# Four written-out engine orders of a two-layer transformer kernel, interleaved in another way

## The chip, the cores and the metric

The kernel runs on one core of one Trainium2 chip. The metric is the device time of one launch in microseconds (us). Three runs of the kernel before gave 624.07, 624.6 and 625.3 us, so its median is 624.6 us. The core has four engines that compute here: TensorE (PE, matrix products and transposes into PSUM), ScalarE (ACT), VectorE (DVE) and GpSimd (POOL). SyncE (SP) issues the transfers. Each engine works through its own queue in order, and the queues meet only at semaphores.

## The reference

Two post-layernorm layers over 8 batches of 256 tokens of 128 features, in float32:

```python
x = L0_attn_x                                   # 8 x 256 x 128
x = layernorm(x + attention0(x))                # 16 query heads of 64, 4 key/value heads, rotary q and k
x = layernorm(x + (quantised(x) @ quantised(weight).T + bias))      # blocks of 32, FP6 grid
x = layernorm(x + local(x) + repeat(global_(segment_means(x))))     # 8 heads in segments of 64, 4 heads over means
x = layernorm(x + max_prob * expert_mlp(x))     # 8 experts 128 -> 256 -> 128, each token takes its best one
```

The batches don't depend on each other. Within a batch each line depends on the one before it.

## The kernel before

One batch is 256 tokens, two tiles of 128 (TT). Its work is cut into named steps. The first attention has `X` (transpose the input), `K`, `V`, eight `Q` (one for each pair of heads), sixteen `S` (scores of one head), `max`, `exp`, `rsums` and `norm` (softmax), eight `Peven` and `Podd` (transposes of the probabilities), eight `O`. Steps that begin with `f_` are the output product and the quantised layer, steps that begin with `t_` are the second layer: the local and the global attention (`t_QK` to `t_Y3`), routing (`t_LG`, `t_route`, `t_1hot`) and the experts (`t_up`, `t_hid`, `t_down`, `t_moe`). `w` steps prepare weights and are issued for batch 0 alone.

A q pair c goes through five steps on four engines: `Q.c` on PE into the one PSUM tile pQ, `qrt.c` on DVE (line 1178, times cosine and sine), `qrope.c` on POOL (line 534), `qhi.c` on ACT (line 918, the rounded part) and `qlo.c` on DVE (line 1185, the rest). `Q.c+1` waits for `qrt.c`, because both use pQ. After `S.c` come `max.c` (DVE, line 1194), `exp.c` (ACT, line 929), then for each pair `rsums` (DVE, line 1201), `norm` (POOL, line 539), and the transposes with their copies `PTeven` and `PTodd` (ACT, line 937). `O.c` is copied by `oT.c` (ACT, line 943). The key side has `krt` (DVE, line 1161), `krope` (POOL, line 528), `khi` (ACT, line 910) and `klo` (DVE, line 1171).

The order of the work is written out by hand: PE_ORDER, ACT_ORDER, DVE_ORDER and POOL_ORDER list the steps of one turn. A turn works at up to three batches at once: a step without a mark belongs to the newest batch, one with ' to the batch before, one with '' to the one before that. `sweep` runs ten turns for eight batches and leaves out the steps of batches that don't exist. Nothing moves a step in its queue, so a step that waits holds everything listed behind it. Two more steps matter in what follows. `t_stats.2` (DVE, lines 1110 to 1126) asks POOL for a reciprocal root (line 507), and `t_norm.2` (line 1140) waits for it; the same holds of `f_stats`/`f_norm` and `t_stats.3`/`t_norm.3`. `t_means` (line 1237) and `t_kL` (line 1242) build the operands of the local attention.

Of the kernel before, what the change touches and what calls it, by code (L numbers as in the profile page):

```python
# [1343 lines left out]
```

## Time and profile before

| | |
|---|---|
| median of 3 runs | 624.6 us |
| the profiled execution | 625.12 us |
| its span on the core | 623.2 us |
| PE busy | 537.5 us, 86% |
| DVE busy | 481.5 us, 77% |
| ACT busy | 380.4 us, 61% |
| POOL busy | 233.4 us, 37% |
| chain that ended last | PE 32%, DVE 29%, issue 27%, ACT 6%, POOL 4% |
| granted TensorE clock, mean | 0.963 |

The first number says how long the launch took. The span runs from the first to the last instruction, and 1.9 us of the profiled execution lie outside it. The busy shares are averages over a filling stretch, the steady turns and a draining stretch. PE's busy time counts matrix products that overlap in the array, so a full row doesn't say that the array has nothing left to give. The chain is the line of work that ended last, followed back from the end.

### The profile page before, as it was taken

To read this page: it belongs to the slowest core of one execution; us is meant where nothing else is said; L and a number is where in the kernel's file an instruction comes from. 1 tells how busy PE (TensorE), PEld (TensorE's weight loads), DVE (VectorE), ACT (ScalarE), POOL (GpSimd) and SP (SyncE) were. 2 spreads that over 40 slices of the span, in tenths; PEclk is the share of its full clock that TensorE was granted. 3 is DMA by queue.
4 is the path that set the end of the run, shared out by engine and by line. 5 is a ranking of instruction groups with operands and counts; after the bars stand their busy time and mean duration, and the time that the engine had idled before them with its cause. 6 is when DMAs were issued, how large, how long until landed. Compare 5 with 4: busy or idle time off the path is not lost.

```text
span 623.2 us, 13051 instructions
## 1 busy us (share of the span) xinstructions
PE 537.5 (86%) x3978; PEld 434.6 (70%) x3978; DVE 481.5 (77%) x1175; ACT 380.4 (61%) x1085; POOL 233.4 (37%) x220
## 2 busy tenths in 40 slices
PE   2677767999989998999999998999899999897576
PEld 1665555679768885778767885788677876685464
DVE  3696999969997799868996899769996899645311
ACT  3579436874777476955777377755786477721221
POOL 2354345443535145333544254424433353411000
PEclk9999959999999999999999999999999999998659
DMA  6500000000000000000000000000000000000000
GB/s 171 165 2 1 18 1 2 1 19 1 8 2 18 3 0 8 0 17 0 8 0 17 0 0 8 0 17 0 8 0 8 0 9 1 2 1 9 1 0 8
DMA packets 12347, 8.37 MB, mean 13 GB/s; under 512 B 1014, under 2 KB 11420, under 8 KB 12316
## 3 DMA queue, kind: packets, MB, share of 16 engines
q1 hardware_dynamic: 12316, 7.99, 4.5%
q8 instruction: 16, 0.26, 0.2%
q14 instruction: 15, 0.12, 0.1%
HBM read 6.94 MB, written 1.05 MB: 13 GB/s over the span
## 4 chain that ended last, share of the span: by engine, by line
PE 32%; DVE 29%; issue 27%; ACT 6%; POOL 4%; DVEq 1%; DMA 1%; SPq 0%; POOLq 0%; ACTq 0%
DVE qs L1185 6%; PE pO L690 5%; PE pP L676 5%; PE pS L662 4%; DVE qrt L1178 3%; DVE negmax L1194 3%; PE pS L663 3%; ACT khi L910 2%; PE pT L841 2%; ACT probs L929 2%; PE pT L745 2%; DVE xa L1140 1%; DVE klo L1171 1%; PE pT L776 1%; PE pQ L590 1%
## 5 line engine op out<-in xcount | busy, mean ns | idle before, releaser
L539 POOL TENSOR_TENSOR probs<-probs,rsums 128x1024 f32<-128x1024 f32 x64 | 121.3, 1895 | 77.6 <-DVE rsums L1201 77.4
L929 ACT ACTIVATE probs<-pS,negmax 128x256 f32<-128x256 f32 x256 | 119.6, 478 | 28.3 <-DVE negmax L1194 26.9
L1185 DVE TENSOR_TENSOR qs<-qrope,qs 64x256 fp32r<-64x256 f32 x128 | 95.5, 746 | 7.1 <-ACT qs L918 2.5
L662 PE MATMUL pS<-khi,qs 128*128 128x256 f32 x256 | 78.6, 329 | 21.3 <-DVE qs L1185 16.5
L534 POOL TENSOR_TENSOR qrope<-qrt 128x256 f32<-128x256 f32 x64 | 48.2, 754 | 126.4 <-DVE qrt L1178 126.3
L1194 DVE TENSOR_REDUCE negmax<-pS 128x2 f32<-128x512 f32 x128 | 85.2, 681 | 6.1 <-PE pS L663 3.9
L937 ACT ACTIVATE probsT<-pP 128x512 f32<-128x512 f32 x128 | 76.9, 601 | 16.1 <-PE pP L676 13.6
L1003 ACT ACTIVATE hid<-pT 128x512 f32<-128x512 f32 x64 | 38.3, 599 | 75.1 <-PE pT L832 75.1
L676 PE MATMUL pP<-cst,probs 128*128 128x128 f32 x512 | 79.1, 277 | 3.6 <-ACT probsT L937 2.7
L918 ACT ACTIVATE qs<-qrope 64x256 fp32r<-64x256 f32 x128 | 52.9, 413 | 35.3 <-POOL qrope L534 33.1
L662 PEld LDWEIGHTS pS<-khi,qs 128*128 128x128 f32 x256 | 50.7, 198 | 33.6 <-issue 26.4
L507 POOL TENSOR_TENSOR rstd<-var,epow 128x2 f32<-128x2 f32 x32 | 22.4, 699 | 136.2 <-DVE var L1124 136.2
L676 PEld LDWEIGHTS pP<-cst,probs 128*128 128x128 f32 x512 | 57.5, 141 | 22.2 <-issue 21.1
L690 PE MATMUL pO<-probsT,V 128*64 128x256 f32 x512 | 69.0, 390 | 1.5 <-ACT oT L943 1.2
L663 PE MATMUL pS<-klo,qs 128*128 128x256 f32 x256 | 69.0, 292 | 0.0
L841 PE MATMUL pT<-hid,w 128*128 128x256 f32 x256 | 66.4, 383 | 0.0
L590 PE MATMUL pQ<-xT_hi,wq_hi 128*128 128x256 f32 x128 | 42.4, 331 | 14.2 <-DVE qrt L1178 13.2
L929 ACT ACTIVATION_READ_ACCUMULATOR probs<-pS,negmax 128x1 f32 x256 | 53.1, 207 | 0.0
L663 PEld LDWEIGHTS pS<-klo,qs 128*128 128x128 f32 x256 | 51.2, 200 | 0.3
L1178 DVE TENSOR_TENSOR qrt<-pQ,cst 128x512 f32<-128x512 f32 x64 | 44.0, 688 | 5.1 <-PE pQ L592 2.1
L690 PEld LDWEIGHTS pO<-probsT,V 128*64 128x64 f32 x512 | 31.7, 136 | 23.0 <-issue 11.2
L841 PEld LDWEIGHTS pT<-hid,w 128*128 128x128 f32 x256 | 44.3, 191 | 4.0 <-ACT hid L1003 0.5
(201 smaller groups left out, 1184.4 us busy)
## 6 DMA issues: line engine op xcount, KB each, us to landing
x_in<-in_L_attn_x SPq DMA_DIRECT2D x8, 128.0 KB, 2.3
w<-in_L_ffn_W SPq DMA_DIRECT2D x1, 1024.0 KB
x_res<-in_L_attn_x SPq DMA_DIRECT2D x8, 128.0 KB, 2.0
out<-fin SPq DMA_DIRECT2D x8, 128.0 KB, 1.8
wq<-in_L_attn_Wq SPq DMA_DIRECT2D x1, 512.0 KB, 4.5
wo<-in_L_attn_Wo SPq DMA_DIRECT2D x1, 512.0 KB
wkv<-in_L_attn_Wkv SPq DMA_DIRECT2D x1, 256.0 KB, 3.3
cst<-in_constants SPq DMA_DIRECT2D x1, 256.0 KB, 3.5
```

The lines of the kernel that those rows point to most:

```text
L539: g.tensor_tensor(probs[:, c % 2], probs[:, c % 2], rsums[:, c % 2, :].unsqueeze(2).to_broadcast([P, 2 * TT, N]), ALU.mult).then_inc(probs ...
L662: mm(o, q, khi[:, kv, :], start=True, stop=False)
L663: last = mm(o, q, klo[:, kv, :], start=False, stop=True)
L676: last = tr(pP[:, kt * N + t * P:kt * N + (t + 1) * P], probs[:, c % 2, h * TT + t, kt * P:(kt + 1) * P], ident)
L690: last = mm(pO[h * DH:(h + 1) * DH, 0:N], V[:, kt, kv * DH:(kv + 1) * DH], probsT[:, c % 2, h, kt * N:(kt + 1) * N], start=(kt == 0), stop ...
L841: last = mm(o, w2[:, c, j, :], hid[:, c % 2, j, :], start=False, stop=(c == E - 1 and j == HC - 1))
L918: s.activation(qs[h * DH:(h + 1) * DH, c % 2, h, :], qrope[h * DH:(h + 1) * DH, c % 2, :], ACT.Copy).then_inc(qhi_ready, 1)
L929: s.activation(probs[:, pair % 2, k, :], pS[:, h, t * N:(t + 1) * N], ACT.Exp, bias=negmax[:, pair % 2, k:k + 1], accum_out=psums[:, pair ...
L937: s.activation(probsT[:, c % 2, h, :], pP[:], ACT.Copy).then_inc((pTeven_ready, pTodd_ready)[h], 1)
L1178: v.tensor_tensor(qrt[:, c % 2, :], pQ[:].rearrange("p a c -> p (a c)"), cossin, ALU.mult).then_inc(qrt_ready, 1)
L1185: v.tensor_tensor(qs[(1 - h) * DH:(2 - h) * DH, c % 2, h, :], qrope[h * DH:(h + 1) * DH, c % 2, :], qs[h * DH:(h + 1) * DH, c % 2, h, :], ...
L1194: v.tensor_reduce(negmax[:, pair % 2, h * TT:(h + 1) * TT], pS[:, h, :].rearrange("p (t k) -> p t k", k=N), AX.X, ALU.max, negate=True).th ...
```

## The change

Only the four order strings differ. No step is added or removed, no wait, no tile and no instruction is altered: each engine has the same steps in the same number. What differs is the place of steps in their queues, and where the turn is cut: the new turn begins some steps after the place where the old one had put X.0, so that many steps lose one mark. With the marks counted from the same batch, these moves are left:

- PE: Q.0, Q.1 and Q.2 are listed one to three steps of other work earlier (Q.0 right behind t_Y3, Q.2 ahead of f_Wo.0), K.0 and K.1 too. S.0 and S.1 come together behind t_up.2. X.0 comes behind Podd.3 of the batch before and no longer ahead of its Peven.3.
- DVE: krt.0 stands ahead of qlo.7', krt.1 and qrt.0 ahead of t_stats.2''. qlo.0 and qrt.2 stand ahead of f_stats.0', max.0 and max.1 ahead of f_norm.0', qrt.4 to qrt.6 one or two steps earlier. qlo.2 follows rsums.0 directly, and rsums.5 with t_sG moves behind xTlo.0.
- ACT: khi.0 stands ahead of oT.7', qhi.0 behind t_hid.0'', t_expL.1 ahead of PTeven.3.
- POOL: krope.0 follows t_stats.2 directly, f_res.0' comes behind qrope.0, and f_norm.1' behind norm.3.
- The w steps move with them: PE's w.0 comes in the first turn behind S.3, DVE's w.5 to w.8 and w.1 come in one row behind qrt.0.

```diff
@@ -85,35 +85,34 @@
 PE_ORDER = """
-    V.0' S.6' t_x2T.0'' Peven.1' Q.5' S.7' w.0' w.1' t_QK.0'' O.0' Podd.1' Q.6' S.8' Peven.2' t_V.0'' S.9'
-    w.2' w.3' Q.7' Podd.2' t_SL.1'' O.1' X.0 Peven.3' S.10' S.11' w.4' w.5' t_SL.0'' Podd.3' O.2' t_Gp.0''
-    S.12' Peven.4' O.3' t_SG.0'' S.13' w.6' w.7' Podd.4' t_PL.0'' K.0 S.14' Peven.5' t_OL.0'' S.15' w.8' w.9'
-    Podd.5' t_oLT.0'' O.4' Peven.6' t_Y3.0'' O.5' Podd.6' K.1 Peven.7' O.6' t_x3T.0'' Podd.7' Q.0 t_LG.0''
-    O.7' f_Wo.0' t_1hot.0'' f_Wo.1' t_up.0'' Q.1 t_up.1'' t_down.0'' t_up.2'' t_down.1'' t_up.3'' S.0
-    t_down.2'' S.1 t_up.4'' Q.2 t_down.3'' t_up.5'' f_xdT.0' t_down.4'' S.2 S.3 t_up.6'' Q.3 t_down.5'' f_F.0'
-    t_up.7'' S.4 t_down.6'' S.5 t_down.7'' Peven.0 t_moe.0'' Q.4 Podd.0
+    O.2' Peven.3' S.10' S.11' Podd.3' X.0 t_Gp.0'' w.6' w.7' Peven.4' S.12' O.3' t_SG.0'' K.0 Podd.4' S.13' t_PL.0''
+    K.1 S.14' Peven.5' w.8' t_OL.0'' S.15' Podd.5' t_oLT.0'' O.4' w.9' Peven.6' t_Y3.0'' Q.0 Podd.6' O.5' Peven.7'
+    O.6' t_x3T.0'' Podd.7' Q.1 t_LG.0'' O.7' Q.2 t_1hot.0'' f_Wo.0' t_up.0'' f_Wo.1' t_up.1'' t_down.0'' t_up.2''
+    S.0 S.1 Q.3 t_down.1'' t_up.3'' t_down.2'' t_up.4'' S.2 t_down.3'' t_up.5'' t_down.4'' S.3 f_xdT.0' t_up.6'' w.0
+    f_F.0' Q.4 t_down.5'' t_up.7'' t_down.6'' t_down.7'' w.1 S.4 S.5 t_moe.0'' w.2 Peven.0 V.0 Q.5 t_x2T.0' Podd.0
+    S.6 t_QK.0' Peven.1 S.7 Q.6 Podd.1 O.0 w.3 t_V.0' Peven.2 S.8 S.9 w.4 w.5 Q.7 Podd.2 O.1 t_SL.1' t_SL.0'
 """
 ACT_ORDER = """
-    PTodd.0' exp.5' t_x2Tsb.0'' Vsb.0' qhi.4' PTeven.1' exp.6' oT.0' PTodd.1' t_qL.0'' exp.7' w.0' w.1' qhi.5'
-    PTeven.2' exp.8' qhi.6' PTodd.2' exp.9' w.10' w.2' w.3' xT.0 PTeven.3' oT.1' t_expL.1'' qhi.7' exp.10'
-    PTodd.3' oT.2' exp.11' w.11' w.4' w.5' PTeven.4' t_expL.0'' exp.12' PTodd.4' t_expG.0'' t_pLT.0''
-    t_pLT1.0'' oT.3' exp.13' w.12' w.6' w.7' PTeven.5' exp.14' PTodd.5' t_oLTsb.0'' t_oGT.0'' exp.15' w.13'
-    w.8' w.9' oT.4' PTeven.6' oT.5' PTodd.6' PTeven.7' oT.6' t_x3Tsb.0'' PTodd.7' t_lexp.0'' oT.7' khi.0
-    t_1hotsb.0'' qhi.0 t_hid.0'' t_hid.1'' t_hid.2'' t_hid.3'' t_hid.4'' qhi.1 exp.0 exp.1 t_hid.5''
-    f_xdTsb.0' qhi.2 exp.2 t_hid.6'' exp.3 t_hid.7'' qhi.3 t_moeT.0'' PTeven.0 exp.4
+    Vsb.0' w.10' PTeven.1' qhi.5' t_qL.0'' PTodd.1' exp.6' exp.7' w.2' w.3' PTeven.2' oT.0' w.11' PTodd.2' exp.8'
+    oT.1' exp.9' qhi.6' w.4' t_expL.1'' PTeven.3' w.5' t_expL.0'' PTodd.3' exp.10' oT.2' w.12' w.6' qhi.7' xT.0
+    PTeven.4' exp.11' exp.12' PTodd.4' w.7' oT.3' t_expG.0'' t_pLT.0'' t_pLT1.0'' exp.13' PTeven.5' exp.14' PTodd.5'
+    exp.15' t_oLTsb.0'' w.13' t_oGT.0'' oT.4' PTeven.6' PTodd.6' w.8' oT.5' PTeven.7' w.9' oT.6' t_x3Tsb.0''
+    PTodd.7' khi.0 oT.7' t_lexp.0'' t_1hotsb.0'' t_hid.0'' qhi.0 t_hid.1'' qhi.1 t_hid.2'' exp.0 t_hid.3'' exp.1
+    t_hid.4'' t_hid.5'' qhi.2 f_xdTsb.0' exp.2 exp.3 w.0 t_hid.6'' qhi.3 w.1 t_hid.7'' t_moeT.0'' qhi.4 PTeven.0
+    exp.4 t_x2Tsb.0' PTodd.0 exp.5
 """
 DVE_ORDER = """
-    rsums.2' t_means.0'' qrt.5' max.7' w.0' qlo.4' t_kL.0'' qrt.6' rsums.3' max.8' max.9' qlo.5' qrt.7'
-    t_vL.0'' t_sL.1'' rsums.4' max.10' max.11' qlo.6' t_sL.0'' t_G.0'' max.12' rsums.5' t_sG.0'' xTlo.0 qlo.7'
-    max.13' t_softG.0'' max.14' rsums.6' t_oL.0'' max.15' rsums.7' krt.0 w.5' t_stats.2'' w.6' t_norm.2''
-    krt.1 w.7' t_x3lo.0'' w.8' t_route.0'' qrt.0 w.1' t_route.1'' klo.0 w.9' f_stats.0' f_norm.0' f_quant.0'
-    qlo.0 f_quant.1' qrt.1 f_quant.2' max.0 max.1 qlo.1 qrt.2 rsums.0 max.2 max.3 qlo.2 qrt.3 f_stats.1' max.4
-    rsums.1 max.5 qlo.3 f_norm.1' w.2' w.3' t_stats.3'' qrt.4 max.6 w.4' t_norm.3''
+    max.10' max.11' qlo.6' t_G.0'' max.12' xTlo.0 rsums.5' t_sG.0'' krt.0 qlo.7' max.13' max.14' t_softG.0''
+    t_oL.0'' rsums.6' max.15' rsums.7' krt.1 qrt.0 w.5' w.6' w.7' w.8' w.1' t_stats.2'' t_norm.2'' t_x3lo.0'' qrt.1
+    w.9' t_route.0'' t_route.1'' klo.0 qlo.0 qrt.2 f_stats.0' max.0 max.1 f_norm.0' f_quant.0' qlo.1 f_quant.1'
+    f_quant.2' qrt.3 max.2 max.3 rsums.0 qlo.2 f_stats.1' qrt.4 rsums.1 qlo.3 max.4 f_norm.1' t_stats.3'' max.5
+    qrt.5 w.2' w.3' max.6 qlo.4 rsums.2 max.7 qrt.6 w.4' t_norm.3'' t_means.0' t_kL.0' w.0 max.8 rsums.3 t_vL.0'
+    qrt.7 max.9 qlo.5 rsums.4 t_sL.1' t_sL.0'
 """
 POOL_ORDER = """
-    f_norm.1'' qrope.4' norm.2' qrope.5' qrope.6' norm.3' w.0' qrope.7' norm.4' norm.5' norm.6' norm.7'
-    t_stats.2'' f_res.0' krope.0 qrope.0 f_stats.0' f_norm.0' f_z.0' qrope.1 f_xd.0' qrope.2 norm.0 qrope.3
-    f_stats.1' norm.1 t_stats.3''
+    krope.0 w.0' qrope.0 f_res.0' qrope.1 qrope.2 f_stats.0' f_norm.0' f_z.0' f_xd.0' qrope.3 norm.0 qrope.4
+    f_stats.1' norm.1 qrope.5 t_stats.3'' norm.2 norm.3 f_norm.1' qrope.6 qrope.7 norm.4 norm.5 norm.6 norm.7
+    t_stats.2'
 """
```

## Rows read from the trace of the kernel before

**Rows 1.** The page's first part: busy time of each engine.
```profile
PE 537.5 (86%) x3978; PEld 434.6 (70%) x3978; DVE 481.5 (77%) x1175; ACT 380.4 (61%) x1085; POOL 233.4 (37%) x220
```

**Rows 2.** Busy time by stretch: start:end, length, engines, granted clock, DMA share, GB/s.
```profile
0.00:75.90 75.90, 49.97 (x328) 40.34 (x328) 51.88 (x100) 47.94 (x138) 29.19 (x32) 1.00 0.26 73
75.90:142.11 66.21, 53.84 (x404) 43.00 (x405) 57.84 (x133) 42.05 (x125) 29.04 (x25) 0.90 0.02 5
346.31:414.67 68.36, 64.07 (x499) 52.28 (x498) 58.46 (x143) 46.40 (x134) 28.45 (x26) 1.00 0.02 6
549.85:623.20 73.35, 52.72 (x303) 41.02 (x301) 26.08 (x99) 16.14 (x32) 6.14 (x9) 0.78 0.01 4
```

**Rows 3.** Timeline of PE: start, duration, instruction, idle before. X.0 twice, S.0 of batch 1.
```profile
316.87 0.44 PE L607 MATMUL pQ<-cst,x_in 128*128 128x128 f32 x2 [0.92 <-DVE qrt L1178]
...
385.24 0.44 PE L607 MATMUL pQ<-cst,x_in 128*128 128x128 f32 x2 [0.91 <-DVE qrt L1178]
...
80.59 0.55 PE L662 MATMUL pS<-khi,qs 128*128 128x256 f32 x1 [5.40 <-DVE qs L1185]
```

**Rows 4.** Waits of DVE, 346.31 to 380.3 (first row), then 325.33 to 346.31.
```profile
DVE xa L1140 <- POOL rstd L507: 1.2, 1, 1.2
...
DVE rsums L1201 <- ACT probs L929: 1.9, 1, 1.9
...
DVE klo L1171 <- ACT khi L910: 1.2, 1, 1.2
...
DVE xa L1140 <- POOL rstd L507: 0.8, 1, 0.8
```

**Rows 5.** Timeline of DVE: the marks that cut a turn.
```profile
105.64 2.35 DVE L1242 SCALAR_TENSOR_TENSOR kL<-pT,bias_cols,cst 128x2048 f32<-128x2048 f32 x1
...
324.90 0.42 DVE L1152 TENSOR_TENSOR xT_lo<-pQ,xT_hi 128x256 fp32r<-128x256 f32 x1
...
346.31 0.42 DVE L1110 TENSOR_TENSOR y<-pF,xb 128x256 f32<-128x256 f32 x1
...
380.30 0.68 DVE L1178 TENSOR_TENSOR qrt<-pQ,cst 128x512 f32<-128x512 f32 x1
```

**Rows 6.** Timeline of DVE and POOL: the same DVE steps alone and beside POOL.
```profile
358.31 0.87 DVE L1185 TENSOR_TENSOR qs<-qrope,qs 64x256 fp32r<-64x256 f32 x2
...
382.27 2.19 DVE L1185 TENSOR_TENSOR qs<-qrope,qs 64x256 fp32r<-64x256 f32 x2
...
381.84 1.90 POOL L539 TENSOR_TENSOR probs<-probs,rsums 128x1024 f32<-128x1024 f32 x1
...
374.12 1.66 DVE L1237 TENSOR_SCALAR means<-segsum 128x16 f32<-128x16 f32 x1
...
373.86 1.89 POOL L539 TENSOR_TENSOR probs<-probs,rsums 128x1024 f32<-128x1024 f32 x1 [0.25 <-DVE rsums L1201]
...
571.28 0.17 DVE L1237 TENSOR_SCALAR means<-segsum 128x16 f32<-128x16 f32 x1
...
336.07 0.93 DVE L1140 TENSOR_SCALAR xa<-y,mean,rstd 128x128 f32<-128x128 f32 x2 [0.81 <-POOL rstd L507]
...
335.93 0.73 POOL L514 TENSOR_TENSOR xb<-x_res,bo_bc 128x256 f32<-128x256 f32 x1
337.75 1.29 POOL L528 TENSOR_TENSOR krope<-krt 128x512 f32<-128x512 f32 x1 [1.10 <-DVE krt L1161]
```

**Rows 7.** The page's costliest groups: mean duration of a qrt and of a max.
```profile
L1178 DVE TENSOR_TENSOR qrt<-pQ,cst 128x512 f32<-128x512 f32 x64 | 44.0, 688 | 5.1 <-PE pQ L592 2.1
...
L1194 DVE TENSOR_REDUCE negmax<-pS 128x2 f32<-128x512 f32 x128 | 85.2, 681 | 6.1 <-PE pS L663 3.9
```

**Rows 8.** Timeline of ACT: oT.7 and khi.0 at the end of an attention.
```profile
340.46 0.38 ACT L943 ACTIVATE oT<-pO 128x256 f32<-128x256 f32 x1 [0.18 <-PE pO L690]
340.74 2.57 ACT L910 ACTIVATE khi<-krope 64x512 fp32r<-64x512 f32 x4
```

**Rows 9.** Busy time by stretch: two microseconds in which no transfer begins.
```profile
28.00:30.00 2.00, 2.00 (x11) 1.98 (x10) 1.63 (x3) 1.67 (x6) 2.00 (x2) 1.00 0.00 0
```

## The prediction

> **What bounds the kernel now.** I read four views, in this order. The page's first part [rows 1] names two busy engines, PE and DVE, and settles nothing, since a steady turn and the two ends are mixed in it. The busy time by stretch [rows 2] separates them. A steady turn (third row) lasts 68.36 us, PE is busy in 64.07 and DVE in 58.46 of them. PE therefore idles 4.3 us a turn; that is what a perfect order could win, some 4.3 x 6 = 26 us. The last stretch, 73 us, is the serial tail of the last batch: no new batch is there to be interleaved with it, so the change finds nothing to move there. The timeline of PE [rows 3] shows what PE waits for where it does wait: at X.0 it stood 0.92 us behind DVE's qrt.7, turn for turn, 385.24 - 316.87 = 68.37 us apart. The waits of DVE [rows 4] then show that DVE hardly ever waits between 346.31 and 380.30 (one wait of 1.2 us), and waits often between 325.33 and 346.31. So a turn is a DVE run and then a latency chain through all four engines. I cut it at three marks of DVE [rows 5]: A, from the start of f_stats.0 to the end of t_kL, 380.30 - 346.31 = 34.0 us; B, from there to the end of the next xTlo, 324.90 + 0.42 + 68.37 - 380.30 = 13.4 us; C, from xTlo to the next f_stats.0, 346.31 - 325.32 = 21.0 us. Together 68.4 us.
>
> One thing inflates the DVE run [rows 6]. A qlo alone takes 0.87 us; beside a norm of POOL it took 2.19, and it ended 0.73 us after that norm (384.46 against 383.74). The tiny means step takes 0.17 us alone and 1.66 beside a norm, and t_norm.2 took 0.93 beside POOL's f_res. A DVE instruction that reads two SBUF tensors, or that copies SBUF to SBUF, stands still until the POOL instruction has ended; those that read PSUM don't (qrt and max keep their 0.69 and 0.68 us [rows 7]). So I charge a meeting as "ends with the POOL step, plus what was left".
>
> **The change part by part.** I walked the new queues from mark to mark, each step at the spacing that the trace shows for it, each start at the latest of its waits.
>
> A, the DVE run. qlo.0 leaves it (0.87) and one qrt net, two out of A and one in (a step costs 0.61 from start to start, 0.08 less than it lasts): -1.5. The wait of 1.2 us for the root [rows 4] gets max.0 and max.1 as cover, but S.0 stands behind t_up.2 and comes about 0.65 us late: -0.5. Meetings with POOL: before, the excess over the lone durations is 4.7 us (four qlo 2.35, means 1.5, t_norm.3 0.44, a quantise step 0.42). In the new order qlo.2 follows rsums.0 directly and norm.0 starts on top of it, excess 1.55; qlo.3 meets qrope.4, 0.55; f_norm.1 meets norm.1, 0.8; t_norm.3 meets norm.2, 0.5; means is free; small ones 0.4: together 3.8, so -0.9. Four short stalls of 0.1 to 0.2 us at changes of chain go: -0.5. A falls by 3.4, to 30.6 us.
>
> B. One qrt and the pair rsums.5, t_sG leave: -1.05. qlo.5 now meets two short POOL steps (f_norm.1, qrope.6) and not norm.3, and qlo.6 meets none: -1.3. New cost: t_expL.1 stands ahead of PTeven.3 on ACT, and it waits for t_sL.1; Podd.3 and X.0 on PE, exp.10, S.12 and at last max.12 and xTlo wait behind it. On DVE 0.4 us of this shows. B falls by 1.95, to 11.4 us. X.0 moves behind Podd.3; qrt.7 is by then done for 4 us, so its wait of 0.92 us goes, and Podd.3's wait of about 1 us stands in its place.
>
> C, the chain. What left A and B is here: rsums.5, t_sG, qrt.1, qlo.0, qrt.2: +2.5. rsums.5 stands behind xTlo and waits for exp.11: +0.95, less 0.6 at rsums.7, whose wait was 1.9 [rows 4]. qrt.0 stands ahead of t_stats.2 and waits for Q.0, which PE issues only behind t_Y3: +1.7; behind it are queued t_stats.2, t_norm.2 and through them PE's x3T. krope.0 now follows the root on POOL, starts with t_norm.2 and lasts 1.29 us [rows 6] where f_res had lasted 0.73: +0.6. On ACT khi.0 (2.57 us) stands ahead of oT.7 (0.38) [rows 8]; f_Wo.0 waits for oT.7, though Q.2 fills most of that. The wait of klo for khi shrinks from 1.2 to 0.2 us: -1.0. But qhi.0 stands behind t_hid.0, which needs t_up.0, which needs all of this; so qlo.0 waits 1.3 us with qrt.2 and f_stats.0 behind it: +1.3. Small terms +0.05. C rises by 5.5, to 26.5 us.
>
> Sum of a turn: -3.4 - 1.95 + 5.5 = +0.15 us. From t_kL of batch 0 to t_kL of batch 6 there are six turns: +0.9 us.
>
> Filling. In the first turn klo starts behind qrt.1 (one qrt later), and PE's w.0 comes behind S.3 at about 28 us; it needs the weights, and from 28 us on no transfer begins [rows 9], so it costs 0 to 0.5 us. The rest of batch 0's attention comes out 1 us ahead and gives it back in the row of w steps behind qrt.0. S.0 of batch 1 stood 5.40 us behind qlo.0 [rows 3]; now qlo.0 and qrt.2 come ahead of f_stats.0, which starts 1.4 us later (77.3 for 75.9). From there to t_kL's start the 29.7 us (105.64 - 75.90 [rows 5]) lose the same 3.2 as A without kL's end: 77.3 + 26.5 = 103.8 for 105.64. Filling: -1.7 us. Draining: khi, krope and Q are absent there, the rest keeps its order: 0, bounds -0.5 to +0.5. SP: x_in is fetched after X.0, over 40 us before it is needed, x_res after f_res.0: both hidden.
>
> The profiled execution's own 625.12 us give 625.12 + 0.9 - 1.7 = 624.3. The median of the runs lies 0.5 below the profiled one: 623.8 us.
>
> Beside this stands a rule of the Trainium skill ("SBUF — State Buffer", section "SBUF: two separate sides"): VectorE and GpSimd share one pair of SBUF ports as an exclusive lock, whichever instruction starts first holds it to its end, and the other fully blocks. The rows agree for DVE blocked by POOL. By the rule a qlo.2 that starts just ahead of norm.0 would push that norm back by its own first half, an estimated 0.3 us a turn more than I charged, and the sum would be 625.6.
>
> **The rivals.** First, slower: the heads of the queues in C decide. q and k steps (qrt.0, krope.0, khi.0) stand ahead of steps on the only chain that PE's f_Wo and t_up hang on, and my walk assumes that each arrives just in time. If Q.0 comes a step later, t_stats.2, x3T, PTodd.7, khi.0, oT.7, f_Wo.0, t_hid.0, qhi.0 and qlo.0 move with it one for one. Price 1.5 us a turn (28.0 for C): 623.8 + 6 x 1.5 = 633. It decides from C = 26.7 on. For it speaks that C holds every long wait of DVE already now [rows 4] and that four steps are put at its heads; against it, that Q.0 needs no more than krt.1 and a free PE, and that a step of PE there lasts 1 us at most.
>
> Second, faster: the DVE run is the true bound, and the meetings with POOL mostly don't happen, because DVE gets in ahead (qlo.2, f_norm.1, t_norm.3 excess 2.9 us of my 3.8). With 1.8 us a turn less: 623.8 - 6 x 1.8 = 613. PE bounds this at 64.07 us a turn [rows 2], 4.3 below now, so there is room. Against it: norm.0 follows rsums.0 within 0.1 us.
>
> Third, the change doesn't do what it says: the steps that lose a mark are a rotation of the same endless list, and if the moves that are left weigh nothing, the time stays 624.6.
>
> **How the numbers follow.** Forecast (gains in A and B, given back in C, 619 to 629) 0.45; slower rival 0.27; faster rival 0.23; nothing moves 0.05. A measurement of this kernel tells from no change what is over about 0.2%, 1.25 us. The forecast itself splits 0.18 faster, 0.16 same, 0.11 slower, since a turn's error of 0.8 us makes 5 us. With the rivals: faster 0.42, same 0.20, slower 0.38. The range of 612 to 634 reaches to both rivals' times; the bounds of the meetings (0 to 3.8 us a turn) and of C lie mostly within it. The likeliest case's own range is 619 to 629.
>
> **What would show it.** Right: the turn, X.0 to X.0, 68 to 69 us; f_stats.0 to the end of t_kL 30 to 31.5; xTlo to f_stats.0 26 to 27.5; t_norm.2 over 1.3 us long; PE waiting 1 to 2 us ahead of x3T and about 1 us ahead of Podd.3 for PTeven.3; no wait at X.0. Wrong: qlo.2 at 0.9 us, a turn under 67.5 or over 69.5, or a drain that differs by over 1 us. What would make it wrong is one missed wait in the chain: each counts six times.

## The result, and the profile after

| | before | changed |
|---|---|---|
| median of four runs each | 624.95 us | 644.59 us |
| lowest and highest | 624.07, 627.4 | 641.8, 646.62 |
| profiled execution | 625.12 us | 641.8 us |
| its mean granted clock | 0.963 | 0.937 |

The change makes the kernel slower, by a ratio of 1.0305, with a 95% interval of 1.0256 to 1.0354. The forecast was 623.8 us with a range of 612 to 634; the time lies 10.6 us above the upper end. Timed a second time with the experiments below, the changed kernel took 644.86 us (1.0287, 1.0249 to 1.0325). Its four runs spread over 4.8 us, and by and large those with a lower granted clock are the longer ones: 641.8 us at 0.937, 644.78 at 0.935, 644.4 at 0.932, 646.62 at 0.925. That spread is the first hint of what the prediction left out.

The line numbers of the changed kernel are one lower than before (L1177 is the qrt line that was L1178). First the page's busy times and its clock row, to be held against [rows 1]:

```profile
PE 538.7 (84%) x3978; PEld 444.2 (69%) x3978; DVE 476.0 (74%) x1175; ACT 380.1 (59%) x1085; POOL 237.6 (37%) x220
...
PEclk9989868889999999889999999899979999998659
```

DVE is busy for 5.5 us less than in [rows 1], and the kernel is 16.5 us longer: DVE was relieved, as meant, and waits instead. The clock row is below 9 tenths in several slices in the middle, where nothing of the kind is in the steady turns of [rows 2].

Busy time by stretch, cut at each f_stats.0 as in [rows 2] (start:end, length, PE, PEld, DVE, ACT, POOL, then granted clock, DMA share, GB/s):

```profile
0.00:81.30 81.30, 53.80 (x336) 43.49 (x337) 55.78 (x104) 48.73 (x140) 31.41 (x34) 0.96 0.24 68
81.30:150.43 69.13, 56.04 (x416) 46.49 (x415) 56.71 (x134) 41.55 (x124) 27.90 (x24) 0.85 0.02 5
150.43:219.27 68.84, 62.39 (x498) 52.27 (x497) 57.51 (x143) 46.11 (x134) 29.11 (x26) 1.00 0.02 7
219.27:290.56 71.29, 64.83 (x498) 54.25 (x497) 57.46 (x144) 46.58 (x134) 29.14 (x26) 0.95 0.02 6
290.56:360.29 69.73, 62.44 (x498) 52.16 (x497) 57.95 (x143) 46.19 (x134) 29.13 (x26) 1.00 0.02 6
360.29:432.07 71.78, 65.00 (x498) 54.18 (x497) 57.32 (x143) 46.33 (x134) 29.14 (x26) 0.95 0.02 5
568.13:639.70 71.57, 51.43 (x295) 39.92 (x293) 25.76 (x99) 15.64 (x31) 6.13 (x9) 0.77 0.01 4
```

Read the length beside the clock. A turn at clock 1.00 lasts 69.7 us (68.4 before; the first steady turn, 68.84, stands against 67.2 before); one at 0.95 lasts 71.3 to 71.8, with the same instructions in it. So two things were added to a steady turn: about 1.3 us that every turn has, and about 2 us that only turns have in which TensorE ran for a while at half clock. The third is the filling: f_stats.0 of batch 0 starts at 81.30, not at 75.90.

What PE waits for, 220 to 500 us (us in total, times, longest):

```profile
PE pT L584 <- DVE xa L1139: 8.1, 4, 2.0
PE pP L675 <- POOL probs L538: 7.5, 4, 1.9
PE pT L584 <- DVE y L1216: 6.6, 4, 1.7
```

Three waits, once a turn each, where the longest PE wait of a turn had been the 0.92 us at X.0 [rows 3]: ahead of x3T 2.0 us, ahead of Podd.3 1.9, ahead of x2T 1.7. They stand in the turns at full clock as well.

The same matmuls of O.3 in a turn at full clock (190.94) and in one where the clock fell (261.13), with the wait that came before, and the clock of two stretches:

```profile
190.94 1.08 PE L689 MATMUL pO<-probsT,V 128*64 128x256 f32 x8
...
257.55 0.63 PE L675 MATMUL pP<-cst,probs 128*128 128x128 f32 x4 [1.87 <-POOL probs L538]
...
261.13 1.80 PE L689 MATMUL pO<-probsT,V 128*64 128x256 f32 x8
...
190.00:194.00 4.00, 3.56 (x29) 2.84 (x29) 2.70 (x11) 3.92 (x15) 0.61 (x1) 1.00 0.00 0
259.30:262.60 3.30, 3.21 (x16) 1.92 (x14) 2.26 (x7) 3.22 (x12) 0.00 (x0) 0.50 0.00 0
```

Some 2 us behind the end of PE's wait of 1.87 us the clock is at 0.50 (1.2 GHz for 2.4), and O.3 takes 1.80 us for 1.08. The second place in the same turn is behind x3T's wait of 2.03 us. From 150 to 504 us, five steady turns, PE has ten waits of 1.87 to 2.03 us, two in each turn. The clock fell within 2 us of the end of four of them (at 259, 280, 399 and 471 us), and not behind the other six, nor behind the four waits of 1.66 us ahead of x2T.

The spans of the two profiled executions differ by 16.5 us. By the cuts of the prediction:

| | before | changed | difference | forecast |
|---|---|---|---|---|
| to the end of t_kL of batch 0 | 108.0 | 110.9 | +2.9 | -1.7 |
| six turns | 409.1 | 423.9 | +14.9 | +0.9 |
| from there to the end | 106.1 | 104.9 | -1.2 | 0 |

### The profile page after: what moved, and what is told of

Read it like the earlier page. It is cut to its first block, busy times and chain, and to the rows that moved or that the text cites. A ratio compares the mean times of both kernels' runs of the same rounds, so it can differ in the third digit from the quotient of the medians.

```text
span 639.7 us, 13056 instructions
## 1 busy us (share of the span) xinstructions
PE 538.7 (84%) x3978; PEld 444.2 (69%) x3978; DVE 476.0 (74%) x1175; ACT 380.1 (59%) x1085; POOL 237.6 (37%) x220
## 4 chain that ended last, share of the span: by engine, by line
DVE 34%; issue 25%; PE 25%; POOL 8%; ACT 6%; DVEq 1%; DMA 1%; SPq 0%; POOLq 0%; ACTq 0%
DVE qs L1184 8%; POOL probs L538 6%; DVE negmax L1193 4%; PE pF L704 4%; DVE xa L1139 3%; PE pP L675 3%; ACT probs L928 2%; PE pQ L589 2%; DVE qrt L1177 2%; PE pS L661 2%; PE pO L689 2%; PE pS L662 1%; DVE kL L1241 1%; ACT khi L909 1%; POOL rstd L506 1%
## 5 line engine op out<-in xcount | busy, mean ns | idle before, releaser
L538 POOL TENSOR_TENSOR probs<-probs,rsums 128x1024 f32<-128x1024 f32 x64 | 123.2, 1925 | 123.7 <-DVE rsums L1200 123.7
L928 ACT ACTIVATE probs<-pS,negmax 128x256 f32<-128x256 f32 x256 | 118.3, 473 | 27.3 <-DVE negmax L1193 25.7
L533 POOL TENSOR_TENSOR qrope<-qrt 128x256 f32<-128x256 f32 x64 | 50.5, 790 | 126.5 <-DVE qrt L1177 123.1
L1193 DVE TENSOR_REDUCE negmax<-pS 128x2 f32<-128x512 f32 x128 | 85.1, 683 | 16.5 <-PE pS L662 16.4
L1184 DVE TENSOR_TENSOR qs<-qrope,qs 64x256 fp32r<-64x256 f32 x128 | 86.9, 679 | 11.2 <-ACT qs L917 6.6
L675 PE MATMUL pP<-cst,probs 128*128 128x128 f32 x512 | 82.1, 284 | 14.2 <-POOL probs L538 12.9
L675 PEld LDWEIGHTS pP<-cst,probs 128*128 128x128 f32 x512 | 59.3, 144 | 29.6 <-POOL probs L538 17.8
L689 PE MATMUL pO<-probsT,V 128*64 128x256 f32 x512 | 73.0, 408 | 1.3 <-ACT oT L942 0.9
L506 POOL TENSOR_TENSOR rstd<-var,epow 128x2 f32<-128x2 f32 x32 | 24.8, 774 | 89.5 <-DVE var L1123 89.5
L1177 DVE TENSOR_TENSOR qrt<-pQ,cst 128x512 f32<-128x512 f32 x64 | 44.1, 689 | 18.3 <-PE pQ L591 16.5
L662 PEld LDWEIGHTS pS<-klo,qs 128*128 128x128 f32 x256 | 51.9, 203 | 0.3
L689 PEld LDWEIGHTS pO<-probsT,V 128*64 128x64 f32 x512 | 33.4, 143 | 23.7 <-issue 11.4
```

Source lines behind the costliest of these rows:

```text
L538: g.tensor_tensor(probs[:, c % 2], probs[:, c % 2], rsums[:, c % 2, :].unsqueeze(2).to_broadcast([P, 2 * TT, N]), ALU.mult).then_inc(probs ...
L662: last = mm(o, q, klo[:, kv, :], start=False, stop=True)
L675: last = tr(pP[:, kt * N + t * P:kt * N + (t + 1) * P], probs[:, c % 2, h * TT + t, kt * P:(kt + 1) * P], ident)
L689: last = mm(pO[h * DH:(h + 1) * DH, 0:N], V[:, kt, kv * DH:(kv + 1) * DH], probsT[:, c % 2, h, kt * N:(kt + 1) * N], start=(kt == 0), stop ...
L928: s.activation(probs[:, pair % 2, k, :], pS[:, h, t * N:(t + 1) * N], ACT.Exp, bias=negmax[:, pair % 2, k:k + 1], accum_out=psums[:, pair ...
L1177: v.tensor_tensor(qrt[:, c % 2, :], pQ[:].rearrange("p a c -> p (a c)"), cossin, ALU.mult).then_inc(qrt_ready, 1)
```

## The experiments

Each is the changed kernel with the edit named, unless it says otherwise. Ratios are against the kernel before, run on the same chip. "Unthrottled turn" is a steady turn at clock 1.00, and a "throttled stretch" is one at 0.50.

**PE kept busy in two of its waits.** Nine matmuls whose result nobody reads, issued ahead of the waits of Podd.3 and x3T. They write into a second half that pF gets for them; the lines that widen pF are left out below.

```
+            def keep_busy():
+                for _ in range(9):
+                    mm(pF[:, 2 * D:4 * D], wq_hi[:, 0, 0:P], wq_hi[:, 0, 0:N], start=True, stop=True)
...
+                        if c == 3:
+                            keep_busy()
                         pe.wait_ge(pTeven_ready, n(b, PAIRS, c + 1))
...
                 if kind == "t_x3T":
+                    keep_busy()
                     pe.wait_ge(xa_ready[1], n(b, 2 * TT, TT))
```

> The changed kernel with PE kept at work in its two longest waits of a turn: nine matmuls of 128x256 (about 1.45 us at full clock) whose result nobody reads, ahead of Podd.3's wait for PTeven.3 and ahead of x3T's wait. Both waits last 1.9 to 2.0 us in the changed kernel, so the work fits inside. Theory clock: the half-clock stretches that come behind these waits in three of six steady turns cost 2 to 2.5 us each (turns of 71.3 to 71.8 us against 68.9 and 69.7 without one); they go, and the time falls by 5 to 9 us, to 636 to 640, all steady turns between 68.8 and 69.8 us. Theory waits alone: the turns differ by something else than the clock, the time stays at 642 to 647 even where the granted clock stays at 1.0. If the nine matmuls don't fit: slower by up to 1 us a turn, 650.

Measured 637.72 us, 1.021 (1.0192 to 1.0228), as the theory of the clock said, and the four runs now within 0.41 us of each other. The steady turns:

```profile
152.81:221.62 68.81, 64.73 (x516) 54.47 (x515) 57.54 (x144) 46.11 (x134) 29.15 (x26) 1.00 0.03 7
221.62:291.32 69.70, 64.84 (x516) 54.40 (x515) 58.04 (x144) 46.16 (x134) 29.18 (x26) 1.00 0.02 6
291.32:361.02 69.70, 64.83 (x516) 54.37 (x515) 57.97 (x144) 46.16 (x134) 29.16 (x26) 1.00 0.02 6
361.02:430.69 69.67, 64.81 (x516) 54.36 (x515) 57.96 (x144) 46.16 (x134) 29.16 (x26) 1.00 0.02 6
```

PE has 18 matmuls more in every turn, and each turn is as long as the unthrottled ones were, 69.7 us. The order of the steps is untouched. t_kL of batch 0 and of batch 6, in the changed kernel and in this run:

```profile
108.52 2.35 DVE L1241 SCALAR_TENSOR_TENSOR kL<-pT,bias_cols,cst 128x2048 f32<-128x2048 f32 x1
...
532.46 2.35 DVE L1241 SCALAR_TENSOR_TENSOR kL<-pT,bias_cols,cst 128x2048 f32<-128x2048 f32 x1
...
112.32 2.34 DVE L1248 SCALAR_TENSOR_TENSOR kL<-pT,bias_cols,cst 128x2048 f32<-128x2048 f32 x1
...
529.02 2.35 DVE L1248 SCALAR_TENSOR_TENSOR kL<-pT,bias_cols,cst 128x2048 f32<-128x2048 f32 x1
```

The six turns take 416.7 us for 423.9, and 409.1 before the change. So 7.2 of their 14.9 us were the clock's, and 7.6 are left at full clock. The 6.9 us between the medians, 644.59 and 637.72, are a balance of that gain and of what the matmuls cost elsewhere: in this execution t_kL of batch 0 ends 3.8 us later. Of these, 1.6 us lie ahead of the first xTlo, which starts at 9.8 to 11.5 us in the executions of all runs; the other 2.2 lie behind it, where the added matmuls are issued too and the clock falls all the same. The other 12.8 us to the kernel before remain, and 637.72 is still 3.7 us above the range of the forecast.

**The changed kernel again**, to see whether the half-clock stretches are bound to places.

> The changed kernel as it is, timed beside the others of this call. If the half-clock stretches fall where they fall by small offsets of time, its runs spread over some 5 us (641 to 647 so far) and its profile shows stretches at other turns than the first one did, while turns without one are again 68.9 (batch 1) and 69.7 us. Rival: the stretches belong to fixed places of the program (259, 280, 399, 471 us) and come back there, with the same turns long.

The first reading failed: they begin at 260, 280, 400 and 472 us, within 1 us of where they were, the same turns are long (71.3, 71.8), and two more came at 495 us, in a turn that now takes 74.1, and at 547. Each lies behind one of the two long waits. Most of it repeats from run to run; the spread of the times (641.78 to 645.22) fits a stretch more or less.

**One DVE step back: qrt.0 behind t_stats.2.** (`krt.1 qrt.0 ... t_stats.2'' t_norm.2''` becomes `krt.1 ... t_stats.2'' qrt.0 t_norm.2''`.)

> The changed kernel with one step of DVE moved back: qrt.0 behind t_stats.2 in place of ahead of it. Theory queue head: t_stats.2 no longer stands behind the wait of 1.7 us for Q.0 and starts 1.4 us sooner after rsums.7, qrt.0 fills the 0.81 us for the root, and x3T with all behind it comes 1.4 us sooner: seven turns, -10 us, with PE's wait ahead of x3T down from 2.0 to about 0.6 us and fewer half-clock stretches (-2 to -6 more): 628 to 635. Rival: the Y3 product, krope.0 or khi.0 is late next and takes the wait over: 642 to 646, t_norm.2 at the same distance from xTlo.

636.83 us, 1.0196 (1.0176 to 1.0217): -7.8 us, 1.8 above the theory's range, with a throttled stretch still in each steady turn. All five begin behind Podd.3's wait of 1.9 us and none behind x3T's, which is now short.

```profile
204.16 0.42 DVE L1109 TENSOR_TENSOR y<-pT,xb 128x256 f32<-128x256 f32 x1 [1.04 <-PE pT L793]
...
205.79 0.69 DVE L1177 TENSOR_TENSOR qrt<-pQ,cst 128x512 f32<-128x512 f32 x1
```

t_stats.2 no longer stands behind the 1.68 us for Q.0, but it meets a wait of 1.04 us of its own, for the Y3 product. PE's wait ahead of x3T fell from 2.03 to 0.81 us, and C from 27.15 at full clock to 26.3 with a stretch in it. So the move gave at least 0.85 of the 1.4 us a turn, and 1.04 went into the wait for Y3.

**One POOL step: krope.0 ahead of the root.** (`krope.0 t_stats.2'' w.0' qrope.0` at the head of POOL's order.)

> The changed kernel with one step of POOL moved: krope.0 ahead of t_stats.2's root in place of behind it. Theory: t_norm.2 on DVE lasts 1.88 us because it stands still for all of krope.0 (1.26 us); beside qrope.0 (0.73 us) it lasts about 0.93 to 0.97 as before the change, x3T and with it f_Wo come 0.9 us sooner, PE's wait ahead of x3T falls from 2.0 to 1.1 us: -0.9 us a turn, and fewer half-clock stretches: 633 to 638, turns without such a stretch 68.8 us. Rival: krope.0 isn't what holds t_norm.2, or f_stats.0 has another thing to wait for: turns stay at 69.7 and the time at 642 to 646.

634.12 us, 1.0127 (1.0099 to 1.0156), the largest gain of a single move; the theory's range held, its turn of 68.8 us did not.

```profile
208.69 1.34 DVE L1138 TENSOR_SCALAR xa<-y,mean,rstd 128x128 f32<-128x128 f32 x2 [0.88 <-POOL rstd L505]
...
208.54 0.72 POOL L532 TENSOR_TENSOR qrope<-qrt 128x256 f32<-128x256 f32 x1
209.22 0.72 POOL L512 TENSOR_TENSOR xb<-x_res,bo_bc 128x256 f32<-128x256 f32 x1
```

t_norm.2 falls from 1.88 to 1.34 us, not to 0.93: its second instruction now meets f_res.0, which follows qrope.0 without a gap. That is half a microsecond a turn, and the one unthrottled turn measures 69.2. The rest of the 10 us is put down to the clock: its four runs are 638.9 us at 0.945, 635.1 at 0.953, 633.13 and 631.92 at 0.955.

**qlo.2 behind f_stats.1 on DVE.**

> The changed kernel with qlo.2 on DVE moved behind f_stats.1. Theory meeting: qlo.2 lasts 2.46 us because norm.0 on POOL starts on top of it, f_stats.1 isn't held by POOL; in the other order qlo.2 takes 1.0 to 1.3 and A falls by 1.0 us in the steady turns and by 1.4 in the filling, where PE has 1.7 us of waiting at x2T to give: 634 to 640. Rival: PE is without any wait from t_stats.2 to x2T, so S.4 and exp.4 set max.4 and the gain stops there: A falls by under 0.4 us, 641 to 646.

635.64 us, 1.0161 (1.0135 to 1.0186). The step in the changed kernel, and in this one:

```profile
231.46 2.46 DVE L1184 TENSOR_TENSOR qs<-qrope,qs 64x256 fp32r<-64x256 f32 x2
...
305.51 0.55 DVE L1116 TENSOR_TENSOR gap<-stats 128x2 f32<-128x2 f32 x1
...
306.56 0.87 DVE L1184 TENSOR_TENSOR qs<-qrope,qs 64x256 fp32r<-64x256 f32 x2
```

The time is in the theory's range and qlo.2 is back at 0.87 us. 0.39 us of norm.0 now fall on the tiny gap step of f_stats.1 (0.55 for 0.16) and 0.46 on a wait for the product f_F. A falls from 31.0 to 30.2 us and an unthrottled turn to 69.0.

**f_norm.1 and qrope.6 ahead of norm.3 on POOL.**

> The changed kernel with two short steps of POOL, f_norm.1 and qrope.6, moved into the 3.9 us in which POOL waits ahead of norm.3. Theory meeting: qlo.5 lasts 1.70 us for 0.87 because it stands still for f_norm.1 and qrope.6; now only qrope.7 can meet it: 0.9 to 1.4 us, and as DVE runs without a wait from f_stats.0 to max.12, B falls by as much (11.6 to about 11.1 in a turn without a half-clock stretch): 638 to 643. Rival: norm.3 comes later in its place, Podd.3 and exp.10 with it, and max.12 waits: B stays, 642 to 646.

638.43 us, 1.0208 (1.0177 to 1.0239). qlo.5 falls to 0.87 us, and B from 11.6 to 10.95. But t_norm.3 of the batch before now meets the moved steps (1.65 us for 1.22), and A rises from 31.0 to 31.5:

```profile
318.75 1.65 DVE L1139 TENSOR_SCALAR fin<-y,mean,rstd 128x128 f32<-128x128 f32 x2
...
326.09 0.87 DVE L1184 TENSOR_TENSOR qs<-qrope,qs 64x256 fp32r<-64x256 f32 x2
```

Net 0.1 us in an unthrottled turn (69.6). A meeting that is moved is not a meeting that is gone; the rest of the 6 us is put down to the clock again (0.940 to 0.948 for 0.925 to 0.937).

**t_expL.1 behind PTeven.3 on ACT.**

> The changed kernel with one step of ACT moved: t_expL.1 behind PTeven.3 in place of ahead of it. Theory: PE's wait of 1.9 us at Podd.3 is that step, which waits for t_sL.1 on DVE; Podd.3 comes 1.4 us sooner, the wait shrinks to under 0.6 us, S.12, max.12 and xTlo come 0.4 to 0.8 us sooner (B from 12.1 to about 11.5 us) and the half-clock stretch behind the wait goes: 636 to 641. Rival: DVE sets B and the wait on PE is slack: B stays, time 643 to 646; then only the clock can move it.

643.13 us, 1.0293 (1.0274 to 1.0312): no difference from the changed kernel can be told.

```profile
404.04 0.63 PE L675 MATMUL pP<-cst,probs 128*128 128x128 f32 x4 [0.45 <-ACT probsT L936]
...
406.79 0.63 PE L675 MATMUL pP<-cst,probs 128*128 128x128 f32 x4 [1.24 <-ACT probsT L936]
```

The wait of 1.87 at Podd.3 became 0.45 there and 1.24 at Peven.4, behind t_expL.0, which waits for the next product of the same DVE run. The throttled stretches did not go with the long wait: in three steady turns (at 192, 264 and 336 us) the clock fell within 1.2 us of the end of that wait of 1.24 us. The page had named POOL as the releaser of that wait; norm.4 happened to end at 257.41, in the same instant as PTeven.3 at 257.40, and this run shows that it was ACT. In an unthrottled turn B is 11.5 us for 11.6: it is set by DVE, so PE's wait there is worth nothing but its clock, as the rival said.

**f_stats.0 ahead of qlo.0 and qrt.2 on DVE.**

> The changed kernel with one step of DVE moved back: f_stats.0 ahead of qlo.0 and qrt.2. Theory: qlo.0 waits 1.0 to 1.3 us for qhi.0, which stands behind t_hid.0 on ACT, and f_stats.0 with the whole DVE run is queued behind that wait; moved ahead it fills the wait, and qlo.0 and qrt.2 fill the 0.67 us for f_stats.0's root: -1.0 to -1.6 us a turn, 633 to 638. Rival: S.0 comes late in its place, since qlo.0 ends 1.5 us later and max.0 waits for it: the gain is given back at max.0, 643 to 646.

648.72 us, 1.0408 (1.0368 to 1.0449), slower than the changed kernel:

```profile
293.48 0.42 DVE L1109 TENSOR_TENSOR y<-pF,xb 128x256 f32<-128x256 f32 x1 [1.55 <-PE pF L704]
```

f_stats.0 waits 1.55 us itself, for f_Wo.1, and now qlo.0 and qrt.2 stand behind that wait. Neither theory had this wait: the step that was to fill a wait had one of its own.

**qhi.0 ahead of t_hid.0 on ACT.**

> The changed kernel with one step of ACT moved: qhi.0 ahead of t_hid.0. Theory: qlo.0's wait of 1.04 us on DVE is qhi.0 behind t_hid.0 behind t_up.0, and f_stats.0 is queued behind it; f_Wo.1 ends 1.1 us ahead of f_stats.0's present start, so f_stats.0 comes 1.0 us sooner and a steady turn without a half-clock stretch is 68.7 us for 69.7: 634 to 640. Rival: the product f_Wo.1 (or S.0) is as late, as it was with f_stats.0 moved alone: at most 0.3 us a turn, 640 to 645.

642.91 us, 1.0291 (1.0268 to 1.0314). f_stats.0 does come 1.0 us sooner (C 26.15 for 27.15), A is 1.0 longer (32.0), and an unthrottled turn is 69.75 as before:

```profile
290.74 0.42 DVE L1109 TENSOR_TENSOR y<-pF,xb 128x256 f32<-128x256 f32 x1
...
294.00 0.69 DVE L1193 TENSOR_REDUCE negmax<-pS 128x2 f32<-128x512 f32 x1 [1.65 <-PE pS L662]
```

max.0 waits 1.65 us for S.0, for 0.66 in the changed kernel: the 1.0 us went from one wait into the next, as the rival said.

**The same, with S.0 and S.1 ahead of t_up.1 on PE.** (`f_Wo.1' S.0 S.1 t_up.1'' t_down.0'' t_up.2'' Q.3`.)

> The changed kernel with qhi.0 ahead of t_hid.0 on ACT, and on PE S.0 and S.1 ahead of t_up.1, t_down.0 and t_up.2. Moving qhi.0 alone brought f_stats.0 1.0 us forward and left max.0 waiting 1.65 us for S.0 where it had waited 0.66. Theory: S.0's place behind t_up.2 was next in line; both together give 1.0 us of DVE's time, a turn without a half-clock stretch of 68.7 to 68.9 us for 69.7, and 633 to 639. Rival: PE is without a gap from x3T to x2T, so what S.0 wins the experts' products lose, and x2T or S.2 waits: 69.3 to 69.7, 640 to 645.

637.85 us, 1.018 (1.0119 to 1.0241). max.0 follows f_stats.0 without a wait, an unthrottled turn is 69.0 us (69.7): 0.7 of the 1.0 us. S.0 and S.1 moved alone were not run, so how much of it needs both moves is open.

**The filling: the row of one-time w steps behind qrt.1, and max.4 ahead of qlo.3.**

> The changed kernel with the row of one-time weight steps w.5 to w.8 and w.1 on DVE (7.2 us) moved behind qrt.1; it is executed in the filling alone. Theory: PE's wait of 3.4 us ahead of Q.2 is qrt.1 behind that row, and f_Wo.0 and f_Wo.1 are queued behind Q.2; they come about 3 us sooner and f_stats.0's wait of 1.2 us goes: f_stats.0 of batch 0 at 80.1 for 81.3, steady turns unchanged, 642 to 644. Rival: no effect, since the row lies in DVE's run either way and f_stats.0 waits for something else: 81.3, 644 to 645.

642.31 us, 1.0265 (1.0241 to 1.0288). Counted from the first xTlo, f_Wo.0 of batch 0 did start sooner (65.6 for 67.0 us), but klo and qlo.0 now stand behind the row, and S.0 waits 3.45 us for them; f_stats.0 comes at 73.8, for 71.5. Of the two places tried for the row, neither takes its 7.2 us off DVE's path. The theory fell, and the small difference in time lies within the spread.

> The changed kernel with max.4 ahead of qlo.3 on DVE, as it was before the change. Theory for the filling: max.4 of batch 0 comes 4.5 us later after xTlo than before the change because qlo.2 and qlo.3 (2.45 and 3.00 us beside norm.0 and norm.1) stand ahead of it; the swap brings max.4 2.9 us forward, exp.4, Peven and with them the end of batch 0's attention by 0.5 to 2 us: rsums.7 at 53 to 54.4 us after xTlo for 54.9 to 55.9. Steady turns unchanged within 0.3 us: 640 to 644. Rival: the filling's attention is set later, at max.8 and S.8, and the 2.9 us are absorbed there: rsums.7 unchanged.

646.74 us, 1.0318 (1.0277 to 1.036). Counted from the first xTlo, max.4 comes 2.5 us sooner (23.4 for 25.9), and 0.9 us of it are left at rsums.7 (54.0 for 54.9; before the change 51.9). Steady turns, which should not have moved, grew to 71.2 us and two of them to over 72 (A 31.7, and two throttled stretches in each turn, one behind x3T's wait and one behind x2T's, which had grown from 1.66 to 2.0 us); the time, above the 640 to 644 of the theory, can't be told from the changed kernel's. So the order around qlo.3 explains 0.9 of the 3.0 us that batch 0's attention lost; the other 2.1 stay open. The clock is not in them: the run with qhi.0 ahead of t_hid.0 has it at 1.00 up to that rsums.7, and the same 54.9 us.

**The moves together.** First qrt.0, krope.0, qlo.2 and the w row as above, with t_expL.1 and t_expL.0 behind PTodd.3; then with the row back and qhi.0 ahead of t_hid.0.

> The changed kernel with five moves at once: qrt.0 behind t_stats.2, krope.0 ahead of the root, qlo.2 behind f_stats.1, the row of w steps behind qrt.1, and t_expL.1 and t_expL.0 behind PTodd.3. Theory: the first two together take away all of PE's wait ahead of x3T (2.0 us a turn), so that PE is bound from K.0 to x2T without a gap, the third takes 1 us of the wait at x2T, and with no wait over 1 us left the clock stays up: turns of 66.7 to 67.7 us and 612 to 622 us in all, below the kernel before. Rival: the gains overlap, because PE's order behind x3T (Q.1, O.7, Q.2, f_Wo.0, t_up.0, f_Wo.1) sets f_stats.0: turns of 68.5 or more, 628 to 636.

> The combination of before (qrt.0 behind t_stats.2, krope.0 ahead of the root, qlo.2 behind f_stats.1, t_expL.1 and t_expL.0 behind PTodd.3) with the row of w steps back at its place, and qhi.0 ahead of t_hid.0. Theory: in the combination f_stats.0 waited 1.04 us through qlo.0 and now doesn't; PE has the time, with 0.8 us of waiting left at x3T and 1.5 at S.12: turns of 66.5 to 67.5 us for 67.5 to 68.6, 616 to 620. Rival: PE's order from x3T to f_Wo.1, which has no gap, sets f_stats.0: 622 to 626.

624.52 us, 0.9992 (0.9975 to 1.0009), and 624.77 us, 1.0002 (0.9982 to 1.0022): both level with the kernel before. The first lies between its theory's range and its rival's, the second in its rival's. Their unthrottled turns are 67.5 to 67.6 us, and each has a throttled stretch that costs 1.1 us in three steady turns, at S.12, where PE waits 1.5 us for qlo.6. qhi.0 gave nothing here either, for the reason seen above.

Then with f_norm.1 and qrope.6 ahead of norm.3, and six idle matmuls ahead of the waits of S.12; and last with S.0 and S.1 ahead of t_up.1.

> As the combination with qhi.0 ahead of t_hid.0, and two things more: POOL's f_norm.1 and qrope.6 ahead of norm.3 (qlo.5 no longer meets them), and six matmuls of 128x256 that nobody reads in PE's wait ahead of S.12, where the half-clock stretches of the combination begin. Theory: qlo.5 falls from 1.70 to 1.0 to 1.3 us and B by 0.4 to 0.7, the clock stays up through all steady turns (a stretch cost 1.1 us in the combination, and one in the kernel as changed up to 2.1): turns of 65.8 to 66.5, 608 to 614. Rival: the added matmuls are late for S.12 and cost what they save: 614 to 620.

> The best combination so far (622.6 us) with S.0 and S.1 ahead of t_up.1 on PE. Theory: max.0's wait of 1.65 us behind f_stats.0 falls to 0 to 0.7; PE has 0.9 us a turn of waiting left at x2T and 0.8 each at x3T and S.12, so the turn falls from 67.5 to 66.4 to 66.8: 615 to 619. Rival: PE's continuous run takes it back, turn 67.2 to 67.5: 621 to 623.

> The best combination (618.8 us) without the six matmuls ahead of S.12. Theory clock: PE waits 0.9 to 1.0 us more at S.12 with nothing running, half-clock stretches come back in two to four of the six turns at 1.0 to 1.5 us each, turns without one stay at 66.8: 621 to 625. Rival: the waits that are left are too short to bring the clock down and the six matmuls only occupy PE: 617 to 619 and no stretch between 110 and 560 us.

622.59 us, 0.9959 (0.9943 to 0.9974); 618.81 us, 0.9881 (0.9852 to 0.991); and the latter without the six matmuls 621.39 us, 0.9935 (0.9916 to 0.9954). The first misses its forecast of 608 to 614: the clock did stay up, but the turn is 67.5 us and not 66, since qhi.0's move went into max.0's wait again. The other two lie in the ranges of their theories. All three lie below the kernel before, the middle one by 6 us, and by 26 below the changed one. Two turns of the middle one:

```profile
214.53:281.37 66.84, 63.12 (x505) 52.79 (x504) 55.88 (x143) 46.23 (x133) 28.78 (x26) 1.00 0.02 7
281.37:348.22 66.85, 63.08 (x505) 52.83 (x504) 55.86 (x143) 46.24 (x133) 28.78 (x26) 1.00 0.02 6
```

A turn is 66.85 us for 68.36 [rows 2]; A 31.06, B 10.83, C 24.95 us. So the rearrangement's gains in A and B were real and could be kept; C, 27.15 us in the changed kernel and 21.0 before it, was what spoiled them. Without the six matmuls the turns at full clock are the same 66.8 us; two throttled turns cost 1.1 us each, and the turn of the last batch 1.1 more.

## Why the prediction was wrong, step by step

The forecast said 68.5 us for a turn, and the turns at full clock are 69.7. By the same marks:

| | before | forecast | at full clock | throttled |
|---|---|---|---|---|
| A, f_stats.0 to the end of t_kL | 34.0 | 30.6 | 31.0 | 31.0 |
| B, to the end of xTlo | 13.4 | 11.4 | 11.6 | 12.1 to 12.6 |
| C, to the next f_stats.0 | 21.0 | 26.5 | 27.15 | 28.2 |
| turn | 68.4 | 68.5 | 69.7 | 71.3 to 71.8 |

(The prediction ended A at the start of the step behind t_kL, 0.09 us ahead of the end of t_kL's record; the columns of the changed kernel take the end.)

Three steps failed, and they add up. To the forecast of 624.3 us for the profiled execution come 7.2 for the clock in the six turns, 6.7 for the sum of a turn (+7.6 at full clock for +0.9), 4.6 for the filling and -1.2 for the drain: 641.6, measured 641.8. With the clock's share gone the time would still lie above the range: the run with PE kept busy shows 637.7 us for an upper end of 634.

**The largest step that failed** is one that the prediction doesn't contain, and so put at nothing: a fall of TensorE's clock. It wrote that PE would wait 1 to 2 us ahead of x3T and about 1 us ahead of Podd.3, and priced these waits by what they delay. It didn't ask what PE does after waiting. In the kernel before, PE's longest wait of a steady turn was 0.92 us and the clock stayed at 1.00; with waits of 1.9 and 2.0 us it fell to half in three of the five steady turns, at 1.6 to 2.1 us each, and the first turn had more of it (0.85 for 0.90 [rows 2]). Keeping PE busy took 7.2 us out of the six turns, and 6.9 net out of the launch. No rival had it either: of the slower ones only "each queue head in C late by 1.5 us" was priced, 633 us.

The Trainium skill has a section that could have raised the question ("TensorE: Matmul & The Clock Gate", section "HAM oscillation — how this bites in real kernels"): matmuls that run in bursts with waits between them can find the clock lowered after each wait, and the page takes half of the throttled time as the loss. The waits in its example are longer than the ones here, so the section alone would not have priced these. The trace agrees on the place, behind the waits, though only behind four of ten. It doesn't agree on the size: 0.95 over 71.78 us is some 7.2 us at 1.2 GHz, an estimated 3.6 us by the page's rule, and the turn was 2.1 us longer than at full clock, presumably because DVE sets part of that stretch.

**The terms of C**, 0.65 us short in all. Right within 0.3 us: the wait of rsums.5 (0.97 for 0.95), of qrt.0 for Q.0 (1.68 for 1.7), of qlo.0 for qhi.0 (1.04 for 1.3), klo's wait gone, PE's wait ahead of x3T at the upper end. Mis-sized, and the second step that failed: krope.0 on t_norm.2 was charged 0.6 and cost 0.95 (1.88 for 0.93 [rows 6]). Missed: t_lexp too stands behind khi.0 and oT.7 on ACT, and t_route.1 waits 0.83 us for it, 2.0 us long for 1.4; the prediction followed khi.0 to oT.7 and f_Wo.0 and no further.

```profile
206.71 1.88 DVE L1139 TENSOR_SCALAR xa<-y,mean,rstd 128x128 f32<-128x128 f32 x2 [0.81 <-POOL rstd L506]
...
206.57 1.26 POOL L527 TENSOR_TENSOR krope<-krt 128x512 f32<-128x512 f32 x1
...
213.48 0.17 DVE L1316 TENSOR_REDUCE lsum<-lexp 128x2 f32<-128x16 f32 x1 [0.83 <-ACT lexp L993]
```

**A and B**, 0.4 and 0.2 us short. qlo.2 at 2.46 us, qlo.3 at 1.3 and t_norm.3 at 1.2 are as charged; f_norm.1 was charged an excess of 0.8 and had 1.5:

```profile
238.33 2.09 DVE L1139 TENSOR_SCALAR xa<-y,mean,rstd 128x128 f32<-128x128 f32 x2
...
231.50 2.12 POOL L538 TENSOR_TENSOR probs<-probs,rsums 128x1024 f32<-128x1024 f32 x1 [0.47 <-DVE rsums L1200]
```

The second row is norm.0, which starts 0.04 us behind qlo.2 and lasts 2.12 us for 1.89: it was held back by 0.2 us, near the 0.3 that the prediction set beside its sum for this.

In B, PTeven.3 behind t_expL.1 made PE wait 1.87 us at Podd.3 and not about 1; DVE felt little of it. X.0 has no wait, as forecast.

**The filling**, the third step, was forecast 1.7 us shorter and is 2.9 longer. Most of the slip is ahead of f_stats.0 of batch 0 (81.3 us for the 77.3 of the forecast), and its source is "the rest of batch 0's attention comes out 1 us ahead": it ends 3.0 us later after the first xTlo. Its qlo.2 and qlo.3 stand ahead of max.4 and last 2.45 and 3.00 us beside two norms. The walk priced these meetings in a steady turn and not in the filling, where DVE has nothing else to put between; a run showed that 0.9 us of the 3.0 come from there. Behind it f_stats.0 waits 1.19 us for f_Wo, and qlo.0 and qrt.2 stand ahead of it as forecast (1.5 us). By the prediction's own numbers (103.8 for 105.64) the filling was -1.8 and not -1.7, and its three chances come to 0.41, 0.21 and 0.38; neither slip matters.

**The drain** was forecast at 0 and is 1.2 us shorter; the run from f_stats.0 to t_kL of the last batch is 1.8 us shorter (22.0 for 23.85), which the walk had booked for A but not for the batch behind the six turns.

**The rivals.** "Faster, the meetings mostly don't happen" is refuted: they happen and are even longer. "Slower, queue heads in C" named the right place and the right sign; C passed its threshold of 26.7 at 27.15, but the step that it feared, Q.0, was not late: it was as late as charged. Its price was 1.5 us a turn; the miss at full clock was 1.2, and 0.6 of that stood in A and B. With the clock (7 us) and the filling (4.6 us) added its 633 become 645, but that it comes so close is luck: its price was too high by 0.3 us a turn, and the drain took 1.2 us back. "Nothing moves" is refuted by the turn, 1.3 us longer at full clock in both profiled executions of the changed kernel and in the one with PE kept busy.

**What is inferred and not shown.** Why the clock falls behind one wait of 2.0 us and not behind the next one of the same length stays open. What it costs outside the six turns isn't measured: the added matmuls change the filling themselves. That the gains of single moves beyond their part in an unthrottled turn are clock (for krope.0 some 7 of 10 us, likewise for qlo.2 and for f_norm.1 and qrope.6) rests on the listed clocks of their runs, not on a trace of each. Of the filling 2.1 us have no cause yet.

## What to carry to other kernels

A walk from wait to wait can be right to 2% of a turn and still miss the result: where a change gives TensorE new or longer waits, price a fall of its clock behind each as a case of its own; matmuls that nobody reads, sized below the wait, kept the clock up here and separated its share from that of the waits. Before a step is moved to fill a wait, look for a wait of its own (f_stats.0 had one), and for the step that waits next (S.0 took all that qhi.0 gave; moved together they paid).
